# Attention scores moved among the query and key transposes of a two-phase layer kernel

### What is the reference?

```python
qkv = shift_token(x) @ wqkv
q, k, v = jnp.split(qkv, 3, axis=-1)          # 8 heads of 64
q = l2norm(q) * qs
k = l2norm(k) * ksc
q, k = rotary_xpos(q, k)
# windows of 128 queries, each with its own and the previous 128 keys
sim = jnp.einsum('bhwid,bhwjd->bhwij', bq * 8.0, bk)
sim = jnp.where(mask, -jnp.finfo(sim.dtype).max, sim)
attn = jax.nn.softmax(sim, axis=-1)
out = jnp.einsum('bhwij,bhwjd->bhwid', attn, bv)
x = x + out @ wo
...                                           # layer norm, gated feed-forward
```

### What does the change do?

In each pass the scores of units 0 and 1 move from behind the last transposes to behind the fourth of eight, and those of unit 2 to behind the sixth. They wait for the first three copies of ScalarE instead of for all copies; the waits for the rest move to the transposes of the probabilities. The table of the exponential is loaded behind ScalarE's third copy instead of behind its last. ScalarE copies the last window of values behind the exponentials of unit 1 instead of ahead of unit 0. VectorE takes the masked maxima of units 0 and 1 ahead of its second copy, and that of unit 2 ahead of its third. The two dummy products are gone.

```diff
--- before.py
+++ after.py
@@ -24,7 +24,6 @@
 
 TURN = ((1, 0), (1, 1), (0, 0), (0, 1), (1, 2), (0, 2), (0, 3), (1, 3))
 DVE_TURN = (3, 5, 7)
-WARM = 2
 AHEAD = 3
 UP_BANK = (4, 6, 0)
 
@@ -295,8 +294,8 @@
                     nc.scalar.activation(dst[:, :, w * P:(w + 1) * P],
                                          ps[:, 4 + n % 2, :].rearrange("p (a t) -> p a t", a=PAIRS),
                                          ACT.Copy).then_inc(qkT_rdy, 1)
-                table(it, 1, ACT.Exp)
-                copy_v(3)
+                    if n == 2:
+                        table(it, 1, ACT.Exp)
 
                 for u in range(NT * PAIRS):
                     w = u // PAIRS
@@ -310,6 +309,8 @@
                         nc.scalar.activation(pr[:, u % AHEAD, j, k0:], sm[:, u % AHEAD, j, k0:], ACT.Exp,
                                              bias=nb[:, u % AHEAD, j:j + 1], scale=qsc[:, 0, w, h:h + 1],
                                              accum_out=rsum[:, w, h:h + 1]).then_inc(pr_rdy, 1)
+                    if u == 1:
+                        copy_v(3)
                     if u % PAIRS == PAIRS - 1 and w > 0:
                         evac_oT(act, it, w - 1)
                 evac_oT(act, it, NT - 1)
@@ -429,8 +430,6 @@
                 dve.wait_ge(pr_rdy, 1 + it * FH * NT)
                 nc.vector.tensor_scalar(qsc[:, 0, :, :], rn[:, 0, :, :], 8.0, None, ALU.mult).then_inc(rn_step, 1)
                 nc.vector.tensor_scalar(qsc[:, 1, :, :], rn[:, 0, :, :], -8.0, None, ALU.mult).then_inc(rn_step, 1)
-                for n in DVE_TURN[1:]:
-                    copy_qkT(n)
                 dve.wait_ge(rn_step, 1 + it * 6 + 6)
 
                 def masked_max(u):
@@ -470,8 +469,11 @@
                                             .to_broadcast([P, FH, DH]), ALU.mult).then_inc(o_rdy, 1)
 
                 U = NT * PAIRS
-                for u in range(AHEAD):
-                    masked_max(u)
+                masked_max(0)
+                masked_max(1)
+                copy_qkT(DVE_TURN[1])
+                masked_max(2)
+                copy_qkT(DVE_TURN[2])
                 for u in range(U):
                     evac_pT(u)
                     if u + AHEAD < U:
@@ -587,9 +589,28 @@
                         project_v(0)
                 project_v(1)
 
+                def scores(u):
+                    w, a = u // PAIRS, u % PAIRS
+                    if u < 2:
+                        pe.wait_ge(qkv_act, 1 + it * 2 * NT + 2 * NT)
+                        pe.wait_ge(rot_m, 1 + it * 2 * NT + 2 * NT)
+                        pe.wait_ge(qkT_rdy, 1 + it * (2 * NT - len(DVE_TURN)) + 3)
+                    else:
+                        pe.wait_ge(sm_rdy, 1 + it * NT * FH + 2 * (u - 1))
+                    k0 = P if w == 0 else 0
+                    for j in range(2):
+                        rows = slice(j * DH, (j + 1) * DH)
+                        last = mm(ps[:, 2 * (u % 2) + j, k0:2 * P], qT[rows, a, w * P:(w + 1) * P],
+                                  kT[rows, a, (w - 1) * P + k0:(w + 1) * P], start=True, stop=True)
+                    last.then_inc(sc_ps, 1)
+
                 for n, (part, w) in enumerate(TURN):
                     if n == 4:
+                        scores(0)
+                        scores(1)
                         project_v(2)
+                    if n == 6:
+                        scores(2)
                     if part == 0:
                         pe.wait_ge(rot_rdy, 1 + it * 2 * NT + NT + w + 1)
                     else:
@@ -602,26 +623,14 @@
                                                    qk[:, w, part, a * P:(a + 1) * P], ident[:, :])
                     last.then_inc(qkT_ps, 1)
 
-                def scores(u):
-                    w, a = u // PAIRS, u % PAIRS
-                    if u < 2:
-                        pe.wait_ge(qkv_act, 1 + it * 2 * NT + 2 * NT)
-                        pe.wait_ge(rot_m, 1 + it * 2 * NT + 2 * NT)
-                        pe.wait_ge(qkT_rdy, 1 + (it + 1) * (2 * NT - len(DVE_TURN)))
-                        pe.wait_ge(qkT_dve, 1 + (it + 1) * len(DVE_TURN))
-                    else:
-                        pe.wait_ge(sm_rdy, 1 + it * NT * FH + 2 * (u - 1))
-                    k0 = P if w == 0 else 0
-                    for j in range(2):
-                        rows = slice(j * DH, (j + 1) * DH)
-                        last = mm(ps[:, 2 * (u % 2) + j, k0:2 * P], qT[rows, a, w * P:(w + 1) * P],
-                                  kT[rows, a, (w - 1) * P + k0:(w + 1) * P], start=True, stop=True)
-                    last.then_inc(sc_ps, 1)
-
                 def transpose_p(u):
                     w = u // PAIRS
                     pe.wait_ge(pr_rdy, 1 + it * NT * FH + 2 * u + 2)
                     pe.wait_ge(pT_rdy, 1 + it * NT * PAIRS + max(0, u - 1))
+                    if u == 0:
+                        pe.wait_ge(qkT_rdy, 1 + (it + 1) * (2 * NT - len(DVE_TURN)))
+                    elif u == 1:
+                        pe.wait_ge(qkT_dve, 1 + (it + 1) * len(DVE_TURN))
                     for j in range(2):
                         for k in range(1 if w == 0 else 0, 2):
                             last = nc.tensor.transpose(ps[:, 4 + u % 2, (2 * j + k) * P:(2 * j + k + 1) * P],
@@ -632,7 +641,7 @@
                     w, a = u // PAIRS, u % PAIRS
                     pe.wait_ge(pT_rdy, 1 + it * NT * PAIRS + u + 1)
                     if u == 0:
-                        pe.wait_ge(v_rdy, 1 + it * NT + NT)
+                        pe.wait_ge(v_rdy, 1 + it * NT + 3)
                     if a == 0:
                         pe.wait_ge(o_rdy, 1 + it * NT + w)
                     k0 = 1 if w == 0 else 0
@@ -648,19 +657,14 @@
                     if w == 0:
                         pe.wait_ge(x2_rdy, 1 + it * KC)
                     pe.wait_ge(oT_rdy, 1 + it * NT + w)
+                    if w == 0:
+                        pe.wait_ge(v_rdy, 1 + it * NT + NT)
                     for a in range(PAIRS):
                         last = nc.tensor.transpose(ps[:, 7, a * P:(a + 1) * P], osb[:, w % 2, a * P:(a + 1) * P], ident[:, :])
                     last.then_inc(oT_ps, 1)
 
                 U = NT * PAIRS
-                scores(0)
-                scores(1)
                 project_v(3)
-
-
-                for _ in range(WARM):
-                    mm(ps[:, 4, :], ident[:, :], wqkv[:, l, 0, 0:512], start=True, stop=True)
-                scores(2)
                 for u in range(U):
                     if u == 0:
                         transpose_p(0)
```

### What did one profiled run look like?

The page is one execution under the profiler, slowest core; times in us unless marked ns, Lnnn a source line. Parts: engine busy times, 40 slices in busy tenths (PEclk is TensorE's granted clock), DMA queues, the critical chain, the costliest instruction groups (busy, mean ns, idle before and its releaser), DMA issues.

```text
span 4218.8 us, 82014 instructions
## 1 busy us (share of the span) xinstructions
PE 3893.5 (92%) x31328; PEld 2626.2 (62%) x31328; DVE 2857.5 (68%) x6236; ACT 1863.5 (44%) x3968; POOL 1587.4 (38%) x1422
## 2 busy tenths in 40 slices
PE   5999999999999999769999999999999999999987
PEld 3555555555555555436776776767767777777675
DVE  3666666666666666468787886777877878878741
ACT  2444444444444444344554554545445545455431
POOL 2111111111111111035565564565655655646542
PEclk9999999999999999979899999899998999999975
DMA  2000000000000000021112111111111111111100
GB/s 107 1 16 1 16 1 16 1 16 1 16 1 16 1 11 1 30 57 21 33 25 47 20 33 40 33 20 46 27 39 26 35 39 32 23 36 35 34 11 6
DMA packets 298164, 102.12 MB, mean 24 GB/s; under 512 B 273200, under 2 KB 286256, under 8 KB 297008
## 3 DMA queue, kind: packets, MB, share of 16 engines
q1 hardware_dynamic: 297776, 96.88, 9.8%
HBM read 71.42 MB, written 25.43 MB: 23 GB/s over the span
## 4 chain that ended last, share of the span: by engine, by line
PE 45%; DVE 5%; issue 3%; POOL 3%; ACT 2%; DMA 1%; SPq 0%; POOLq 0%; DVEq 0%; ACTq 0%
PE d_ps L1854 8%; PE d_ps L1943 3%; PE d_ps L1955 3%; PE d_ps L1832 3%; PE d_ps L2048 3%; PE d_ps L2067 3%; PE d_ps L1928 3%; PE d_ps L1890 3%; PE d_ps L2033 2%; PE d_ps L1997 2%; PE d_ps L1989 2%; PE d_ps L1981 2%; PE d_ps L1965 1%; PE d_ps L1869 1%; DVE d_acc L1518 1%
## 5 line engine op out<-in xcount | busy, mean ns | idle before, releaser
L225 POOL TENSOR_TENSOR f_qk<-f_m 128x512 f32<-128x512 f32 x128 | 162.8, 1272 | 1390.8 <-DVE f_m L412 1390.8
L1518 DVE SCALAR_TENSOR_TENSOR d_acc<-d_ps,d_cw,d_acc 128x511 f32<-128x511 f32 (+2 forms) x576 | 425.4, 743 | 85.5 <-ACT d_acc L1288 71.9
L1854 PE MATMUL d_ps<-d_xnT,d_wqkv 128*128 128x512 f32 x768 | 393.8, 638 | 10.0 <-DVE d_acc L1518 10.0
L310 ACT ACTIVATE f_pr<-f_sm,f_nb,f_qsc 128x256 f32<-128x256 f32 (+1 forms) x512 | 289.1, 566 | 159.9 <-DVE f_nb L449 157.9
L711 PE MATMUL f_ps<-f_m,f_w 128*128 128x512 f32 (+1 forms) x768 | 338.0, 594 | 15.1 <-DVE f_m L493 15.1
L1288 ACT ACTIVATE d_acc<-d_ps,d_cw 128x512 f32<-128x512 f32 x192 | 148.4, 774 | 329.7 <-PE d_ps L1854 328.9
L443 DVE CUSTOM_DVE_ANT_0 f_sm<-f_ps,f_mask 128x256 f32<-128x256 f32 (+1 forms) x512 | 179.9, 387 | 135.7 <-PE f_ps L617 133.2
L1155 POOL TENSOR_TENSOR d_qk<-d_m 128x512 f32<-128x512 f32 x128 | 162.2, 1267 | 286.6 <-DVE d_m L1529 278.0
L1160 POOL TENSOR_TENSOR d_rn<-d_ss,d_mhalf 128x8 f32<-128x8 f32 x128 | 220.9, 1726 | 129.1 <-DVE d_ss L1539 126.6
L711 PEld LDWEIGHTS f_ps<-f_m,f_w 128*128 128x128 f32 (+1 forms) x768 | 134.1, 178 | 215.3 <-issue 211.4
L642 PE MATMUL f_ps<-f_v,f_pT 128*128 128x64 f32 x1792 | 237.1, 273 | 18.2 <-DVE f_pT L457 18.2
(11 more groups left out here) (211 smaller groups left out, 9324.5 us busy)
## 6 DMA issues: line engine op xcount, KB each, us to landing
d_wqkv<-in_dwqkv SPq DMA_DIRECT2D x32, 768.0 KB, 4.6
blocks_scratch<-d_LT SPq DMA_DIRECT2D x128, 64.0 KB, 2.1
d_T<-inverse_scratch SPq DMA_DIRECT2D x128, 64.0 KB, 2.3
f_xin<-in_x SPq DMA_DIRECT2D x8, 512.0 KB, 5.2
xnT_scratch<-f_xT SPq DMA_DIRECT2D x8, 512.0 KB, 4.0
gate_scratch<-f_gate SPq DMA_DIRECT2D x8, 512.0 KB, 2.6
d_xnT<-xnT_scratch SPq DMA_DIRECT2D x8, 512.0 KB, 6.7
d_xnG<-xnT_scratch SPq DMA_DIRECT2D x8, 512.0 KB, 5.6
```

The source lines that it names most:

```text
L310: nc.scalar.activation(pr[:, u % AHEAD, j, k0:], sm[:, u % AHEAD, j, k0:], ACT.Exp, bias=nb[:, u % AHEAD, j:j + 1], scale=qsc[:, 0, w, h:h ...
L1518: V.scalar_tensor_tensor(out=a[:, k:], in0=ps[:, CV_BANK[n], 0:T - k], scalar=cw[:, X, s * CT + t, TAPS - 1 - k:TAPS - k], in1=a[:, k:], o ...
L1854: last = mm(ps[:, CV_BANK[n], :], wqkv[:, X, k, t * P:(t + 1) * P], xnT[:, k, :], start=k == 0, stop=k == KC - 1)
```

### How fast was the old version?

| what | value |
|---|---|
| median of 3 runs | 4212.41 us (4197.55 to 4213.65) |
| time of the profiled execution | 4220.61 us |
| its span | 4218.8 us |
| TensorE busy with matmuls | 3893.5 us, 92% of the span |
| VectorE busy | 2857.5 us, 68% |
| ScalarE busy | 1863.5 us, 44% |
| GpSimd busy | 1587.4 us, 38% |
| mean granted clock of TensorE | 0.95 |

### What was expected?

TensorE's program order was taken to set the pace in the first phase's 16 passes. Dummies 30.1 plus key wait 14.0 less new wait 3 gave 41 us, with perhaps 2 more: 4212 - 43 = 4169 us, range 4148 to 4194 us.

### Faster or slower?

Faster: a run takes 1.3% less time than it did.

The changed kernel takes 4150.94 us (median of 4 runs, 4145.30 to 4157.24), the kernel before 4209.74 us in the same comparison: ratio 0.9866, 95% interval 0.9838 to 0.9893, which is 59 us less, give or take 12. Ratios leave out executions counted as slow (over 1.5% above the fastest of their kernel), of which this study has one: 4290.30 us, among the ten of the kernel before without dummies.

A forecast was written before the change was run, and what follows sets the result against it.

The forecast's parts named there:

- The dummies' 30 us and the 14 us of waits as removable: First phase, 16 passes on TensorE: dummy products (30.1 us) and the wait on VectorE's copy of transposed keys (14.0 us) go.
- Exponentials of two units under the projection of the last values: ScalarE, each pass: with the table loaded earlier they run there, so the first transposes of probabilities find their input ready.
- A new wait of 0.2 us for the first transposed queries: First scores of each pass would wait for queries ScalarE copies just before: 0.2 us a pass, 3 us in all.
- The wait on the copied probabilities left as it is: TensorE's wait on copied probabilities, 18.2 us over the first phase, was taken to stay unchanged.
- the 2 us from exponentials that run further ahead: First phase: perhaps 2 us more gain from exponentials that run further ahead.
- The clock not at stake: TensorE, first phase: clock granted in full, even in 2.5 us with 1.62 busy, so it doesn't look at stake.
- The way to end slower: Without dummies the clock halves as the softmax loop opens: some 4 us a pass, 4280 us; slower by over 0.5%: 0.04.

### Why was the prediction right, and where it was short?

The main cause of the 59 us: TensorE no longer spends, in each of 16 passes, 1.88 us on two dummy products and 0.88 us on the wait for the copied keys, and it can do without the dummies only because ScalarE now has the first exponentials ready. The second phase starts at 1739.4 us instead of 1799.3 us. By start times in one pass, the stretch from the fourth of the eight transposes to the first products with the values shrank from 11.97 us to 8.22 us. Of these 3.75 us the dummies are 1.81 (their rows of 1.88 us overlap the next ones), the wait for the copied keys is 0.88, a wait ahead of the seventh transposes 0.30 and the first wait for copied probabilities 0.44; the remaining 0.3 us are products that follow closer where no wait parts them.

Without the dummies and with the copy of the last values moved behind the first exponentials, all else as before, the second phase started 28.7 us earlier; the moved scores, their maxima and the earlier table bring the other 31.2 us. Undone alone in the changed kernel, the dummies return 27.5 us, the late table load 21.5 us, the late scores of the third unit (a unit is one window of one pair of heads) 18.2 us, and the early copy of the last values 88.8 us. These four don't add up to the gain, since the last three open waits that several edits together had closed, and the last one also drops the clock.

*The dummies' 30 us and the 14 us of waits as removable.* Right for the change as a whole: the wait is gone, and the dummies put back cost 27.5 us. Not right of the dummies by themselves. Taken out of the kernel before with nothing else, they made it slower (ratio 1.0025): 0.88 us came free in a pass at full clock, and a wait of 1.21 us for exponentials opened. With the copy of the last values moved behind the exponentials of the second unit as well, the same removal brought 28.7 us.

*Exponentials of two units under the projection of the last values.* Right, and it carries the result. After the change the first exponential starts at 296.48 us, under the last values (from 296.28 us), and the transposes of probabilities follow at 298.00 us without a wait. With ScalarE's copy of the last values put back ahead of the exponentials TensorE waited 1.63 us there, with the table load put back behind ScalarE's last copy 0.94 us.
The Trainium skill (ScalarE: Activation LUTs, What ACT_TABLE_LOAD costs) gives about 1283 ns for the load and 2.66 us with the drain. The trace agrees on the load, 1.28 us; from its start to the first exponential it was 1.40 us with the load put back late, so the measurement decides against the larger figure for this place.

*A new wait of 0.2 us for the first transposed queries.* It did not come: ScalarE's copy of them ran from 290.67 to 291.29 us, the first scores start at 291.44 us, right behind transposes that began at 290.79 us, and no wait is shown.

*The wait on the copied probabilities left as it is.* This is the step that failed, and with it the size: 43 us forecast, 59 measured. That wait lost its first time in each pass (64 times before, 48 after), because the masked maximum of the third unit no longer stands in front of the copy of the first unit's probabilities on VectorE. A wait of 0.30 us ahead of the seventh transposes, which the sum didn't have, went too, as the third unit's scores now fill it. With these scores and their maximum alone put back, both waits returned and a pass grew by 1.0 to 1.1 us. The two waits are 12 us over the phase, the closer starts 5 us, the 0.2 us that did not come 3 us; against them the dummies were 1 us smaller than forecast, and no run shows the 2 us from exponentials that run further ahead. That makes the missing 17 us. All but small misses point one way, and the measured 4150.94 us lies only 3 us above the lower end of the forecast range: the range caught what the sum lacked.

*The clock not at stake.* The forecast held, the clock is 1.00 over the phase after the change as before. The argument did not: it took one stretch with 1.62 us busy of 2.5 us at full clock as proof. In the kernel before without dummies that same wait was followed by a second one, TensorE was busy 3.65 of 5 us, and the granted clock went from 1.00 to 0.50 in 6 of 16 passes of the profiled execution, which added 48 us: 33.8 us later at the second phase, where the freed time alone would have made it some 12 us earlier (the small rest lies ahead of the first and behind the last scores).
The Trainium skill (TensorE: Matmul & The Clock Gate, What's actually happening) has the throttled state, 1.2 GHz, as the default, which activity releases to 2.4 GHz. The trace agrees on the two levels, 1.00 and 0.50; that activity releases the clock isn't borne out for two passes of the changed kernel with the copy of the last values put back early, where it stayed at 0.50 for some 45 us with TensorE shown busy all the time.

*The way to end slower.* The prediction named it, a clock at half without the dummies, at some 4 us a pass. The mechanism is real and shows in two partial versions: the kernel before without dummies (ratio 1.0025; 6 of 16 passes, 2.7 to 12.7 us each) and the changed kernel with the early copy of the last values (ratio 1.0089; 6 of 16 passes, up to 20 us each). The change escapes it since it takes away the waits and not only what filled them: without dummies but with the copy moved as well, the clock stayed at 1.00. What stays open is why some passes with the same waits kept their clock, as at 655 us in the trace of the kernel before without dummies (TensorE busy 3.69 of 5 us, clock 1.00).

### What carries over to other kernels?

Before a filler is taken out, look at what the next instruction waits for at the moment the filler ends: here 1.88 us of dummy products covered 1.2 us of waiting for another engine, and they paid for themselves through the clock as well. Take away the wait first, then the filler. When scores, maxima or copies are moved, read the other engine's order too: 0.44 us a pass came from a VectorE instruction that merely stood ahead of one that TensorE needed.

### What did the runs show of the hardware?

TensorE's clock, once fallen, could stay down while the engine was busy without a gap: in the changed kernel with ScalarE's copy of the last values put back ahead of the exponentials it was at 0.50 from 1,285 to 1,330 us, with TensorE shown busy 5.00 of 5.00 us in each stretch of that time, and in one more pass from 950 to 995 us, while in four others of the same trace it was back within some 15 us. At 0.50 a pair of scores that had taken 0.70 us took 1.23 us. Equal passes differed by up to 20 us that way, so a mean over passes hides what happened; the length of each pass shows it.
